# A 64-tile tower kernel: mirrored lags added in flight by accumulating gathers, row statistics and the LoRA scale on ScalarE, the power spectrum on VectorE, and the next tile's transposes behind the up product

## The chip, the cores and the metric

The kernel runs on one core of a Trainium2 chip. Time is device microseconds of one execution. The kernel before takes 2235.45 us (median of three runs, 2233.57 to 2239.88). The profile comes from a further execution of its own, which took 2227.65 us, of which the trace spans 2225.9 us.

## What is computed

The input is 64 matrices of 128 x 64 complex numbers; the output is 64 tiles of 128 rows and 1024 columns. Three stages follow each other:

```python
h = _L0_tok_ref(log_dt, Lambda, x, 1024)       # einsum of x with exp(dt*Lambda*pos): (64, 128, 1024)
h = h + _L0_attn_ref(_layernorm(h))            # below
h = h + _L0_ffn_ref(_layernorm(h), W_org, lora_down, lora_up, lora_keys, Wq)

# attention by autocorrelation
f = rfft(xh); corr = irfft(f * conj(f))
weights, delay = top_k(corr, 6)                # int(log(1024)) = 6
tmp_corr = softmax(weights)
out = sum over the six of x rolled by delay, times tmp_corr

# ffn
base = x @ W_org.T
q = x.mean(axis=1) @ Wq.T; coeffs = softmax(q @ lora_keys.T / sqrt(128))     # 8 experts
delta = sum over e of coeffs[e] * (x @ lora_down[e]) @ lora_up[e]            # rank 64 each
```

The autocorrelation is symmetric: lag d and lag 1024 - d have the same value. The six largest are therefore lag 0, and in the usual case two pairs of a lag and its mirror and one lag of a third pair. Lag 512 is its own mirror and has no partner; where it is among the first two, the third best takes the free places.

## The kernel before

`tables` and `generate` make the first stage and write it to DRAM (`k_rows`). They do not change; the third function, `tower`, starts about 270 us into the trace and does the rest, one tile of 128 x 1024 per step.

A step handles several tiles at once, each at another stage. In the code `has(r, u, off)` guards the work on tile 2r + u + off, so in step u: tile u+4 is loaded, tile u+3 is normalised and folded (`xn`, `evn`, `odd`, `fo`, `fh`), tile u+2 goes through the transform, the squares, the inverse transform and the search for lags, tile u+1 gets its rolled copies added and its second layer norm, and tile u goes through the products of the ffn and is stored. Each engine runs its own program in a fixed order, and semaphores tie the programs together; `upto(engine, name, r, u, off)` waits until `name` has been counted for tile u + off.

The places that matter here, with the lines of the profile:

- VectorE (DVE) finds the three best lags of tile u+2 (L1029 to L1048), builds the five nonzero lags and their values by multiplications and additions on tiny tiles, and raises `vals_ready`.
- GpSimd (POOL) waits for that, adds the row bases (`idx`, L840), and issues five indirect DMAs (L843), one for each lag: each fetches 128 rows of 4 KB from `k_twice`, where every row stands twice end to end, into its own buffer `gb[:, s]`.
- In the next step VectorE adds each buffer with its weight to `part_sum` (L959, four times) and to `x2` (L963, the last). The last one raises `x2_ready`. The buffers are then free and the next `idx` may be used.
- VectorE also makes the statistics of both layer norms (`stats`, L942 to L949: of `kt` for tile u+3, of `x2` for tile u+1), scales the down product with the expert weights (L1000, `hs`), and splits float32 tiles into a float16 high and low part (`fh`, `ph`, `hh`, `xT`).
- GpSimd adds the two squares of the spectrum (L816, `pw`), folds the odd part (L820 to L827) and takes the power -1/2 for both norms.
- ScalarE (ACT) normalises (L857, L904), squares (L862), makes the high parts, and copies the transposed tile out of PSUM (L917, eight with an accumulated sum), then starts `part_sum` with the unrolled tile (L926).
- TensorE (PE) runs, in this order: forward transform of tile u+2 (L1123), the small mean product (L1154), down product of tile u (L1099), the first quarter of the base product (L1106), inverse transform of tile u+2 (L1131), the rest of the base product (L1106), transposes of tile u+1 (L1137), LoRA up product of tile u (L1114).
- SyncE (SP) issues the plain DMAs and the three DMA transposes of a step in a fixed order: load of `kt`, store of `out`, transpose of `ph`, two copies of `kt` to `k_twice` (which wait for `x2_ready`), transpose of `hh`, transpose of `fh`, load of `kb`.

The functions that the change touches:

## Time and profile before

| | |
|---|---|
| median of three runs | 2235.45 us |
| the profiled execution | 2227.65 us |
| span of its trace | 2225.9 us |
| mean granted TensorE clock | 0.942 |
| PE busy | 1863.2 us (84%) |
| DVE busy | 1747.2 us (78%) |
| ACT busy | 880.3 us (40%) |
| POOL busy | 896.4 us (40%) |
| DMA: indirect gathers (q0) | 23.1% of 16 engines' span |
| DMA: everything SP issues (q1) | 44.8% |

The busy columns say who works, not who is waited for: no engine is full, and two are near 80%. The chain that ended last and the waits tell what a step is made of. Each row of a timeline gives start, duration, engine and line, and in brackets how long the engine sat idle before it and for whom.

### The profile page before, as it was taken

Reading aid. Unit: us, or ns where it says so; the run is one execution under the profiler, and the core shown is the slowest. Engines: PE = TensorE matmul, PEld = TensorE weight load, DVE = VectorE, ACT = ScalarE, POOL = GpSimd, SP = SyncE. Lnnn points to the kernel's source line nnn. Section 1 sums busy time; section 2 is a strip of 40 time slices with the busy share of each in tenths; the row PEclk is TensorE's granted clock in tenths of the full one; section 3 lists DMA queues with packets and bytes.
Section 4 is the critical chain, followed back from the end, with each engine's and each line's share of the span. In section 5 each row is a group of like instructions: output and inputs, shape, how many; then the busy total and the mean of one; then the engine's idle time right before and its main releaser. Section 6 shows DMA issues by size and latency. Waiting matters only on the chain.

```text
span 2225.9 us, 32317 instructions
## 1 busy us (share of the span) xinstructions
PE 1863.2 (84%) x9620; PEld 1031.6 (46%) x9620; DVE 1747.2 (78%) x3520; ACT 880.3 (40%) x2395; POOL 896.4 (40%) x913
## 2 busy tenths in 40 slices
PE   0477526999999999999998999999998999989999
PEld 0355413444444444444444454444444444444444
DVE  8999657788777778878877778878787777877873
ACT  6799733333333333333333333333333333333331
POOL 3000044444444444444444444444444444444431
PEclk9988857999999999999999999999999999999999
DMA  5377775677777766677777776667676776666662
GB/s 211 99 220 218 213 262 156 211 217 226 220 209 226 220 204 206 206 214 217 226 218 211 224 217 201 207 211 217 217 226 206 223 223 209 206 204 209 216 189 86
DMA packets 388360, 461.93 MB, mean 208 GB/s; under 512 B 280560, under 2 KB 280944, under 8 KB 388208
## 3 DMA queue, kind: packets, MB, share of 16 engines
q1 hardware_dynamic: 342256, 293.86, 44.8%
q0 software_dynamic: 46080, 167.79, 23.1%
q8 instruction: 10, 0.16, 0.0%
q14 instruction: 14, 0.11, 0.0%
HBM read 260.25 MB, written 134.22 MB: 177 GB/s over the span
## 4 chain that ended last, share of the span: by engine, by line
DMA 24%; DVE 19%; DVEq 18%; issue 11%; PE 6%; POOL 4%; POOLq 3%; ACT 1%; ACTq 0%; SPq 0%
DMA gb<-k_twice,idx 23%; DVE part_sum L959 5%; DVEq L960 4%; DVEq L1021 4%; PE acc L1106 4%; POOL gb L843 4%; POOLq L841 3%; DVEq L1008 3%; DVE ph L993 3%; DVE st L942 2%; DVEq L944 2%; DVE m L1029 2%; DVEq L1033 2%; DMA pT<-ph 1%; DVE fo L1012 1%
## 5 line engine op out<-in xcount | busy, mean ns | idle before, releaser
L1106 PE MATMUL acc<-w,xT 128*128 128x512 f16 x3072 | 709.6, 389 | 0.0
L1106 PEld LDWEIGHTS acc<-w,xT 128*128 128x128 f16 x3072 | 309.4, 101 | 371.7 <-issue 34.2
L959 DVE SCALAR_TENSOR_TENSOR part_sum<-gb,wfac,part_sum 128x1024 f32<-128x1024 f32 x256 | 377.3, 1474 | 131.0 <-DMA gb<-k_twice,idx 127.0
L843 POOL DMA_INDIRECT gb<-k_twice,idx x320 | 314.9, 984 | 154.2 <-issue 154.2
L1114 PE MATMUL acc<-u,hT 128*128 128x512 f16 x1536 | 342.0, 379 | 0.0
L1099 PE MATMUL hps<-d,xT 128*128 128x512 f16 x1536 | 341.9, 379 | 0.0
L1131 PE MATMUL fe<-inv,pT 128*128 128x258 f16 x768 | 129.0, 334 | 177.9 <-DMA pT<-ph 177.9
L1123 PE MATMUL fe<-fwd,foT 128*128 128x256 f16 x1536 | 185.4, 279 | 52.9 <-DMA foT<-fh 52.9
L1099 PEld LDWEIGHTS hps<-d,xT 128*128 128x128 f16 x1536 | 150.9, 101 | 166.5 <-issue 0.3
L1114 PEld LDWEIGHTS acc<-u,hT 128*128 128x128 f16 x1536 | 150.3, 98 | 167.1
L830 POOL TENSOR_TENSOR n<-c,mhalf 128x1 f32<-128x1 f32 x64 | 35.2, 550 | 468.9 <-DVEq L949 468.9
L857 ACT ACTIVATE xn<-kt,n 128x1024 f32<-128x1024 f32 x64 | 79.4, 1241 | 300.4 <-POOL n L810 300.4
L582 PE MATMUL ps_k<-wav,wp 128*128 128x256 f32 x512 | 136.6, 433 | 71.6 <-DVE wp L566 71.6
L1123 PEld LDWEIGHTS fe<-fwd,foT 128*128 128x128 f16 x1536 | 153.1, 100 | 89.1 <-issue 50.1
L1131 PEld LDWEIGHTS fe<-inv,pT 128*128 128x128 f16 x768 | 84.3, 115 | 228.9 <-issue 207.3
L917 ACT ACTIVATE xT<-tr 128x128 f16<-128x128 f32 x512 | 133.6, 292 | 114.5 <-PE acc L1106 99.3
L1080 DVE TENSOR_TENSOR xT<-tr,xT 128x512 f16<-128x512 f32 x128 | 88.5, 692 | 109.1 <-ACT xT L917 109.0
L877 ACT ACTIVATE hh<-hs 128x512 f16<-128x512 f32 x64 | 40.3, 630 | 327.7 <-DVE hs L1000 327.7
L840 POOL TENSOR_TENSOR idx<-lag,rowbase 128x5 uint32<-128x5 uint32 x64 | 75.6, 1180 | 221.2 <-DVEq L1048 221.2
L816 POOL TENSOR_TENSOR pw<-sq 128x512 f32<-128x512 f32 x64 | 96.4, 1507 | 155.4 <-ACT sq L862 155.4
L904 ACT ACTIVATE x2n<-x,n 128x1024 f32<-128x1024 f32 x64 | 79.4, 1240 | 200.7 <-POOL n L832 200.7
L582 PEld LDWEIGHTS ps_k<-wav,wp 128*128 128x128 f32 x512 | 111.4, 220 | 96.6 <-ACT kst L522 42.4
(180 smaller groups left out, 2643.2 us busy)
## 6 DMA issues: line engine op xcount, KB each, us to landing
k_twice<-kt SPq DMA_DIRECT2D x128, 512.0 KB, 3.6
k_rows<-kst SPq DMA_DIRECT2D x64, 512.0 KB, 6.4
kt<-k_rows SPq DMA_DIRECT2D x64, 512.0 KB, 10.3
kb<-k_rows SPq DMA_DIRECT2D x64, 512.0 KB, 8.3
out<-x SPq DMA_DIRECT2D x64, 512.0 KB, 9.4
gb<-k_twice,idx POOLq DMA_INDIRECT x320, 8.8
wa<-in_w_re SPq DMA_DIRECT2D x16, 256.0 KB, 2.8
wb<-in_w_im SPq DMA_DIRECT2D x16, 256.0 KB, 3.0
```

The lines of the kernel that those rows point to most:

```text
L582: last = nc.tensor.matmul(ps[:, j, q * PART:(q + 1) * PART], wp[:, u, j, 2 * q:2 * q + 2].rearrange("p a c -> p (a c)"), wav[:, u, j], sta ...
L816: G.tensor_tensor(pw[:, :], sq[:, 0], sq[:, 1], ALU.add).then_inc(S["p_ready"], 1)
L843: G.indirect_dma_start(gb[:, s], None, twice[u % 2], bass.IndirectOffsetOnAxis(ap=idx[:, s:s + 1], axis=0)).then_inc(gathered[s], 16)
L917: last = A(xT[:, t, 0, c], tr[:, b, (c % 4) * P:(c % 4 + 1) * P], ACT.Copy, accum_out=xsum[:, c:c + 1])
L959: stt(part_sum[:, :], gb[:, s], wf[:, t, s:s + 1], part_sum[:, :], ALU.mult, ALU.add)
L960: dve.drain()
L1021: dve.drain()
L1099: m = mm(hps[:, :], x[:, a, c], d16[:, b, c], start=first, stop=last)
L1106: m = mm(acc[:, o], x[:, a, c], w16[:, b, c, o * 512:(o + 1) * 512], start=c == 0 and (a, b) == (0, 0), stop=False, skip_group_check=True)
L1114: m = mm(acc[:, o], hT[:, a, c], u16[:, b, c, o * 512:(o + 1) * 512], start=False, stop=c == RC - 1 and a == 1, skip_group_check=True)
L1123: m = mm(fe[:, part // 2, (part % 2) * Q:(part % 2 + 1) * Q], foT[:, a, 2 * part + c], fwd[:, b, 2 * part + c], start=c == 0 and (a, b) == ...
L1131: m = mm(fe[:, part, 0:MS], pT[:, a, 2 * part + c], inv[:, b, 2 * part + c], start=c == 0 and (a, b) == (0, 0), stop=c == 1 and a == 1)
```

## The change

Six things are done at once.

1. **Gathers.** Three gathers go out as before, for the lags 0 to 2. The mirrored lags are then gathered with `compute_op=ALU.add` into buffers 0 and 1: the DMA adds the fetched row to what lies in the buffer. Each of the two is issued when its first gather has landed (`landed`, a wait of POOL). A lag and its mirror share one weight, so VectorE adds three buffers instead of five, in the order 2, 0, 1. `x2_ready` comes with buffer 1. POOL's drain behind `idx` is replaced by a semaphore.
2. **Lags.** The selection is written with `copy_predicated` and another set of tiny operations; the weights are made for four values, and the sum of the exponentials counts two of them twice.
3. **Statistics of the first norm.** VectorE's `stats(kt, ...)` is gone. ScalarE sweeps the tile twice (a Copy and a Square with bias, each with an accumulated sum; `rows`), and POOL makes mean, variance and the power from them (`scale1`), for tile u+4 now, behind the second norm's two operations and ahead of `idx`.
4. **LoRA scale.** VectorE makes eight coefficients (`coef`), and ScalarE scales the down product with eight activations of 128 x 64.
5. **Power spectrum.** VectorE adds the two squares, POOL no longer does.
6. **Order.** TensorE does the transposes of tile u+1 behind the up product of tile u. ScalarE starts `part_sum` ahead of its eight copies, and `xn` moves behind the high part of `ph`.

TensorE, one step of the loop, before (`tr<-ident,x2n` are the transposes, `acc<-u,hT` the up product, `acc<-w,xT` the base product, `fe` the two transforms):

```order
L1123 MATMUL fe<-fwd,foT 128x256 x24
L1154 MATMUL mean<-sc,mean_of 128x8
L1099 MATMUL hps<-d,xT 128x512 x24
L1106 MATMUL acc<-w,xT 128x512 x12
L1131 MATMUL fe<-inv,pT 128x258 x12
L1106 MATMUL acc<-w,xT 128x512 x36
L1137 MATMUL tr<-ident,x2n 128x128 x8
L1114 MATMUL acc<-u,hT 128x512 x24
```

and the same step of TensorE in the changed kernel:

```order
L1160 MATMUL fe<-fwd,foT 128x256 x24
L1191 MATMUL mean<-sc,mean_of 128x8
L1136 MATMUL hps<-d,xT 128x512 x24
L1143 MATMUL acc<-w,xT 128x512 x12
L1168 MATMUL fe<-inv,pT 128x258 x12
L1143 MATMUL acc<-w,xT 128x512 x36
L1151 MATMUL acc<-u,hT 128x512 x24
L1174 MATMUL tr<-ident,x2n 128x128 x8
```

Ahead of the mean product of the next step there now stands only the forward transform behind the transposes; the up product stood there too.

POOL, the end of a step, before (`n` are the norm factors, `idx` the addresses of the gathers):

```order
L827 TENSOR_TENSOR fo<-odd 128x256
L830 TENSOR_TENSOR n<-c,mhalf 128x1 [waits stats2]
L832 TENSOR_TENSOR n<-c,n 128x1 [waits rstd2]
L840 TENSOR_TENSOR idx<-lag,rowbase 128x5 [waits vals_ready,x2_ready,doubled1]
L843 DMA gb<-k_twice,idx 128x1024 x5
```

and POOL at the same place in the changed kernel:

```order
L847 TENSOR_TENSOR n<-c,n 128x1 [waits rstd2]
L717 REGISTER_ALU
L812 TENSOR_TENSOR c<-rows,per 128x1 [waits row_sum]
L814 TENSOR_TENSOR share<-rows,per 128x1 [waits row_squares]
L816 TENSOR_TENSOR c<-share,per 128x1 [waits share1]
L819 TENSOR_TENSOR n<-c,mhalf 128x1 [waits kept1,stats1]
L821 TENSOR_TENSOR n<-c,n 128x1 [waits rstd1]
L857 TENSOR_TENSOR idx<-lag,rowbase 128x5 [waits vals_ready,x2_ready,doubled1]
L862 DMA gb<-k_twice,idx 128x1024 [waits idx_ready]
L862 DMA gb<-k_twice,idx 128x1024 x2
L867 DMA gb<-k_twice,idx 128x1024 [waits gathered0]
L867 DMA gb<-k_twice,idx 128x1024 [waits gathered1]
```

Five small operations and a wait for ScalarE now stand ahead of `idx`, and two waits for gathers stand between the third DMA and the last.

The diff, cut to its core:

```diff
-GATHERS = 5
+GATHERS = 3
+LAGS = 5
...
+            def scale1(r, u, off):
+                a = (u + off) % 2
+                upto(pool, "row_sum", r, u, off)
+                G.tensor_tensor(c1[:, a, 1:2], rows1[:, 0:1], per[:, 0:1], ALU.mult).then_inc(S["mean1"], 1)
+                upto(pool, "row_squares", r, u, off)
+                G.tensor_tensor(share[:, :], rows1[:, 1:2], per[:, 1:2], ALU.mult).then_inc(S["share1"], 1)
+                upto(pool, "share1", r, u, off)
+                G.tensor_tensor(c1[:, a, 0:1], share[:, :], per[:, 2:3], ALU.add).then_inc(S["stats1"], 1)
...
+                    for s in range(2):
+                        landed(s, r, u)
+                        pool.sem_inc(may_gather, 1)
+                        G.indirect_dma_start(gb[:, s], None, twice[u % 2],
+                                             bass.IndirectOffsetOnAxis(ap=idx[:, 3 + s:4 + s], axis=0),
+                                             compute_op=ALU.add).then_inc(mirrored[s], 16)
...
+            def rows(r, u, off):
+                a = (u + off) % 2
+                dma_upto(act, k_loaded, r, u, off)
+                A(swept[:, :], kt[:, a], ACT.Copy, accum_out=rows1[:, 0:1]).then_inc(S["row_sum"], 1)
+                upto(act, "mean1", r, u, off)
+                A(swept[:, :], kt[:, a], ACT.Square, bias=c1[:, a, 1:2], accum_out=rows1[:, 1:2])\
+                    .then_inc(S["row_squares"], 1)
...
+                    upto(act, "h_lo", r, u, -1)
+                    upto(act, "coef_ready", r, u, 0)
+                    upto(act, "down_done", r, u, 0)
+                    for e in range(E):
+                        last = A(hs[:, e * R:(e + 1) * R], hps[:, e * R:(e + 1) * R], ACT.Copy, scale=coef[:, e:e + 1])
+                    last.then_inc(S["hs_ready"], 1)
...
             def step(r, u):
-                if has(r, u, 3):
-                    a = (u + 3) % 2
-                    dma_upto(dve, k_loaded, r, u, 3)
-                    stats(kt[:, a], st, mv, c1[:, a], "stats1")
...
+                if has(r, u, 2):
+
+                    upto(dve, "sq_done", r, u, 2)
+                    V.tensor_tensor(pw[:, :], sq[:, 0], sq[:, 1], ALU.add).then_inc(S["p_ready"], 1)
+                    V.tensor_copy(nk[:, :], n1[:, u % 2]).then_inc(S["kept1"], 1)
                 if has(r, u, 1):
                     upto(dve, "acc0_done", r, u, 1)
-                    gather_sum(r, u, (0, 1))
+                    gather_sum(r, u, 2)
...
-                if has(r, u, 1):
-                    upto(pe, "xT_lo", r, u, 0, 2)
-                    upto(pe, "x2n_ready", r, u, 1)
-                    transposes(tr_flat, x2n[:, :], 8).then_inc(S["t3_done"], 1)
                 if has(r, u, 0):
                     upto(pe, "h_turned", r, u, 0, 16)
...
                     m.then_inc(S["acc_done"], 1)
+                if has(r, u, 1):
+                    upto(pe, "xT_lo", r, u, 0, 2)
+                    upto(pe, "x2n_ready", r, u, 1)
+                    transposes(tr_flat, x2n[:, :], 8).then_inc(S["t3_done"], 1)
```

## Rows read from the trace of the kernel before

**Rows 1.** The page, section 4: the last chain's shares of the span, by line.
```profile
DMA gb<-k_twice,idx 23%; DVE part_sum L959 5%; DVEq L960 4%; DVEq L1021 4%; PE acc L1106 4%; POOL gb L843 4%; POOLq L841 3%; DVEq L1008 3%; DVE ph L993 3%; DVE st L942 2%; DVEq L944 2%; DVE m L1029 2%; DVEq L1033 2%; DMA pT<-ph 1%; DVE fo L1012 1%
```

**Rows 2.** The instructions of line L840: count, durations, first and last start.
```profile
L840 POOL TENSOR_TENSOR idx<-lag,rowbase x64: 193/1196/1197, 316.1 to 2169.4; 128x5 uint32<-128x5 uint32 x64
```

**Rows 3.** The last chain around one step: start us, us, what.
```profile
1026.24 1.22 POOLq L841
...
1028.66 1.04 POOL gb L843
...
1031.25 8.44 DMA gb<-k_twice,idx
1039.71 1.93 DVE part_sum L959
...
1055.24 1.22 POOLq L841
```

**Rows 4.** Windows of the step: length, busy by engine, PEclk, DMA share, GB/s.
```profile
1037.00:1040.00 3.00, 3.00 (x16) 1.35 (x15) 1.82 (x4) 1.80 (x4) 1.97 (x2) 1.00 1.00 365
...
1026.20:1055.20 29.00, 27.20 (x150) 14.54 (x149) 23.35 (x53) 10.17 (x29) 12.75 (x14) 1.00 0.73 217
```

**Rows 5.** TensorE's timeline, parts of one step.
```profile
1086.14 1.04 PE L1137 MATMUL tr<-ident,x2n 128*128 128x128 f32 x8
1087.01 5.34 PE L1114 MATMUL acc<-u,hT 128*128 128x512 f16 x24
1092.19 2.78 PE L1123 MATMUL fe<-fwd,foT 128*128 128x256 f16 x24
...
1104.37 1.49 PE L1131 MATMUL fe<-inv,pT 128*128 128x258 f16 x12 [1.49 <-DMA pT<-ph]
...
1113.46 1.04 PE L1137 MATMUL tr<-ident,x2n 128*128 128x128 f32 x8
```

**Rows 6.** Groups by line and form: xcount, busy us, mean ns, idle before.
```profile
L1131 PE MATMUL fe<-inv,pT 128*128 128x258 f16 x768 | 129.0, 334 | 177.9 <-DMA pT<-ph 177.9
...
L959 DVE SCALAR_TENSOR_TENSOR part_sum<-gb,wfac,part_sum 128x1024 f32<-128x1024 f32 x256 | 377.3, 1474 | 131.0 <-DMA gb<-k_twice,idx 127.0 <-issue 0.2
...
L1000 DVE SCALAR_TENSOR_TENSOR hs<-hps,soft,ex 128x512 f32<-128x512 f32 x64 | 48.1, 751 | 15.5 <-issue 12.2 <-PE hps L1099 3.2
...
L857 ACT ACTIVATE xn<-kt,n 128x1024 f32<-128x1024 f32 x64 | 79.4, 1241 | 300.4 <-POOL n L810 300.4
...
L531 ACT ACTIVATE pr<-wb,s2b 128x64 f32<-128x64 f32 x512 | 123.8, 336 | 14.7 <-DVE s2b L548 14.7
```

**Rows 7.** That step's gathers, issue to landing: first, second, third, fifth.
```profile
DMA to landing us min/median/max: 6.3/6.3/6.3
...
DMA to landing us min/median/max: 6.7/6.7/6.7
...
DMA to landing us min/median/max: 8.4/8.4/8.4
...
DMA to landing us min/median/max: 11.0/11.0/11.0
```

**Rows 8.** VectorE's timeline: statistics of `kt`, output addition, last addition, `sc`.
```profile
1032.32 0.68 DVE L942 BATCH_NORM_STATS2 st<-kt 128x6 f32<-128x512 f32 x1
...
1034.38 1.28 DVE L975 SCALAR_TENSOR_TENSOR x<-acc,scale,x 128x1024 f32<-128x1024 f32 x1
...
1047.73 1.28 DVE L963 SCALAR_TENSOR_TENSOR x<-gb,wfac,part_sum 128x1024 f32<-128x1024 f32 x1
...
1090.42 0.22 DVE L1087 TENSOR_REDUCE sc<-xkq 128x8 f32<-128x64 f32 x1
```

**Rows 9.** DMA queue of the gathers, 900 to 1400 us: packets, MB, share.
```profile
q0 software_dynamic: 12240, 44.57, 27.6%
```

**Rows 10.** POOL's timeline: the second norm's last operation.
```profile
1051.71 0.19 POOL L832 TENSOR_TENSOR n<-c,n 128x1 f32<-128x1 f32 x1
```

**Rows 11.** The page, section 6: the transpose of `ph`, median us to landing.
```profile
pT<-ph SPq DMA_TRANSPOSE x64, 3.1
```

More of the change, by code:

```diff
@@ L634, in tower @@
         ex8 = sb("ex8", [P, E])
+        coef = sb("coef", [P, E])
         soft = sb("soft", [P, 4])
-        st = sb("st", [P, 12])
-        mv = sb("mv", [P, 2])
+        swept = sb("swept", [P, L], F16)
+        rows1 = sb("rows1", [P, 2])
+        share = sb("share", [P, 1])
+        per = sb("per", [P, 3])
         st2 = sb("st2", [P, 12])
@@ L817, in step, with landed @@
+            def landed(s, r, u):
+                if isinstance(r, int):
+                    pool.wait_ge(gathered[s], 16 * (2 * r + u + 3))
+                else:
+                    pool.wait_ge(gathered[s], r * 32 + 16 * (u + 3))
+            def step(r, u):
+                if at(r, u, FIRST):
+                    scale1(r, u, 3)
                 if has(r, u, 3):
@@ L832, in step @@
                     G.tensor_tensor(n2[:, 1:2], c2[:, 1:2], n2[:, 0:1], ALU.mult).then_inc(S["norm2"], 1)
+                if has(r, u, 4):
+                    scale1(r, u, 4)
                 if has(r, u, 2):
@@ L898, in step @@
                     A(u16[:, 0], up_st[:, :, :], ACT.Copy, scale=scale[:, 2:3]).then_inc(up_hi, 1)
+                if has(r, u, 4):
+                    rows(r, u, 4)
                 if has(r, u, 1):
@@ L1037, in step @@
[L1037 to L1043 removed]
+                    V.max_index(i8[:, :], best[:, 1], cb[:, 1:HALF + 1])
@@ L1044, in step @@
+                    V.tensor_copy(pick[:, 1, 0:3], best[:, 1, 0:3])
+                    V.tensor_copy(pick[:, 1, 3:4], cb[:, 0:1])
                     ts(nv0[:, :], cb[:, 0:1], -1.0)
                     dve.drain()
-                    stt(lag[:, 3:5], own[:, :], mir[:, 2:3], keep[:, 0:2], ALU.mult, ALU.add)
-                    stt(val[:, 3:5], own[:, :], m8[:, 2:3], keep[:, 2:4], ALU.mult, ALU.add)
+                    ts(own[:, :], i8[:, 0:2], float(HALF - 1), None, ALU.is_equal)
+                    V.tensor_copy(best[:, 0, 0:3], i8[:, 0:3])
@@ new lines, in step @@
+                    V.tensor_copy(pick[:, 0, 0:3], i8[:, 0:3])
+                    dve.drain()
+                    V.copy_predicated(pick[:, :, 0:2], own[:, :].unsqueeze(1).broadcast_to([P, 2, 2]),
+                                      best[:, :, 2:3].broadcast_to([P, 2, 2]))
+                    V.copy_predicated(pick[:, :, 2], own[:, 0:1].broadcast_to([P, 2]), best[:, :, 0])
+                    dve.drain()
+                    V.copy_predicated(pick[:, :, 2], own[:, 1:2].broadcast_to([P, 2]), best[:, :, 1])
```

166 lines of the change are left out of this document (74 added, 92 removed).

## The prediction, as it was put on record

> **What bounds the kernel now.** I read the last chain first. Its shares [rows 1] say that no engine sets the time: 23% is waiting for a gather to land, some 20% is VectorE's many lines, TensorE's largest has 4%. A chain made of one transfer and one engine over and over is a loop, so next I look for its period and what closes it. `idx` runs 64 times from 316.1 to 2169.4 us, a mean of 29.4 us from one to the next [rows 2]. In the step I follow it is 29.0 (1026.24 to 1055.24) [rows 3]. The loop: `idx`, the issues, the landing of the third gather (starts 1031.25, lands 8.4 later), and from 1039.71 on VectorE without a pause until the next `idx` at 1055.24. So 13.5 us belong to POOL and the DMA and 15.5 to VectorE. In between VectorE did 23.35 us of work in 29.0 [rows 4].
>
> Two others are nearly as long, and both matter once the loop shrinks. TensorE: from transposes to transposes 27.32 us, with 1.49 of them idle before the inverse transform [rows 5], so 25.8 of work. It waits 177.9 us in all at that place, 2.8 a step [rows 6]: it is paced, not pacing. The DMA engines: share 0.73 over the step, but 1.00 from 1037 to 1040, in the middle of the gathers [rows 4]. That shows in the landings: the first three take 6.3, 6.7 and 8.4 us and the fifth 11.0 [rows 7]. They start at 1028.66, then 1.35 and three times 1.24 apart (the third at 1031.25 [rows 3]), so counted from `idx` they land at 8.7, 10.5, 13.4 and, the fifth, 18.5. From the second on one lands every 2.7 us or so. That is a queue, not a latency.
>
> **The change, part by part.** All times of the new loop count from the start of `idx`.
>
> VectorE loses the statistics of `kt` (1032.32 to 1034.38, 2.1 us [rows 8]), two of five additions (1474 ns mean each, 2.9) and `hs` (0.75) [rows 6]. It gains the sum of squares, the same size as `hs` and so 0.7 us, and some 0.6 of tiny operations. Net 4.5 us: its work falls from 23.35 to about 19. It no longer sets the loop by its amount. I count the new index code like the old, with 0.3 us either way.
>
> The gathers now stand twice in series. Three go out; the first lands at 8.7 as before. The fourth may go at 8.8, the fifth behind the second's landing at 10.5, so at 10.6. Only then does the last addition run. It and all that follows up to the next `idx` took from 1047.73 to 1055.24, 7.5 us [rows 8, 3], and those instructions stay in the same order. So the new loop is: landing of the fifth + 7.5 + what POOL adds.
>
> The fifth's landing is the unknown: no accumulating transfer is in this trace. Floor: issued at 10.6 with the best latency of the burst, 6.3, it lands at 16.9; the old fifth landed at 18.5 with the same bytes in the queue, and I take that as the practical floor. Above: to add into a buffer the DMA must read the buffer too, another 512 KB each. The gathers' queue has 27.6% of 500 us for 85 gathers (12,240 packets, 144 each) [rows 9], 1.6 us of all 16 engines per 512 KB. Two full second reads are 3.2 us, and since the engines are full there, they are not hidden: 21.7. I take half the way, 20.1, for no row is nearer to either end. So 18.5 to 21.7 are the ends, and a price beyond, one more transfer each, would be 24.9.
>
> POOL ahead of `idx`: the second norm's last operation ends at 1051.90 [rows 10]. Then come the mean (0.2), ScalarE's Square over 1024 columns (1.24 as `xn` [rows 6], and an estimated 0.2 to read its sum), two small operations (0.2 to 0.5 each), the power and a product (0.8 together). That ends at 1054.9 at best and 1055.6 if each small operation costs 0.5, against 1055.24. I take 0.2, ends 0 and 0.5. Loop: 20.1 + 7.5 + 0.2 = 27.8, or 1.2 less than 29.0.
>
> TensorE's reordering. Before, the transposes ended at 1087.01, and the sum `sc` that the mean product waits for was done at 1090.64 [rows 5, 8], 3.6 us later, hidden by the up product (5.2) and the forward transform. Now only the transform, 2.8, stands over it: about 1.0 us of new wait a step. TensorE's own loop becomes 25.8 + 1.0 = 26.8 plus what is left of the wait for `pT`. From `sc` on TensorE has the mean, the down product and the first quarter of the base product before it needs `pT`: from the transform's end at 1094.97 to 1102.88, 7.9 us [rows 5]. VectorE needs from the same point the output addition (1.28 [rows 8]), the maximum (0.4), the squares' sum (0.7), the addition of buffer 2 (1.4, over ScalarE's high part), the coefficients (0.4) and the low part (0.9), 5.1 in all by the sizes of [rows 6]; the transpose lands 3.1 later [rows 11], with 0.2 of handovers 8.4. So 0.5 us of wait stay, and 1.2 where buffer 2, landing at 13.4, is late: TensorE's loop 27.3 to 28.0. It is level with the gather loop; neither gives the other much room. In return the second norm's `x2n` has 5.2 us more time, which ScalarE's two sweeps need.
>
> ScalarE gains two sweeps (2.9 us) and eight scalings (336 ns at most each [rows 6], 2.7), and stood at 10.17 of 29.0 [rows 4]: 16 of 28, not a bound. Its scaling makes `hs` some 2 us later than VectorE did. On VectorE the low part of `hh` stands ahead of the last addition, so what is late there holds up the loop: nothing if `hh` is there before the fifth gather, 0.7 (one operation of `hs`'s size) if it comes with it, all 2 us if nothing covers it. I take 0.1 a step, since the landing covers most of it.
>
> Ends of the program: the last tiles have no transform to hide `xT` (about 3.6 us twice) and a slower `hs`; the first three tiles get their statistics through two engines. I add 8 us.
>
> Sum: 62 steps x (-1.2 + 0.1) = -68, + 8 = -60. The profiled execution goes from 2227.65 to about 2168. The median of the runs shown is 7.8 above the profiled one, so the forecast for the median is 2175.
>
> **A rule against the change.** The landings above show a queue that is full while the gathers run, 2.7 us a transfer. The Trainium skill, page "Collectives: The Full Stack", section "The bandwidth ceiling: the fold count and why AG ≠ RS ≠ AR", says that an add inside the DMA costs nothing in arithmetic but needs two source reads on the same ring, and so halves the rate. No row here shows an accumulate; by that rule the whole 3.2 us would be paid. That is the third rival below.
>
> **The rivals.**
> - Forecast A: the extra read is half hidden, loop 27.9 with `hh`'s 0.1, 2175. For it: TensorE's loop, worked out apart, comes to 27.3 to 28.0 too.
> - B: the extra read is hidden, the fifth lands at 18.5 or before, and TensorE's 27.3 becomes the bound. -1.7 x 62 + 8 = -97: 2138. For it: a busy share counts a transfer's waiting too, so there may be room beside full engines. With no wait left for `pT` at all (26.8) it would be 2107. Against it: the share of 1.00.
> - C, slower: both accumulating gathers pay the second read in full. The fifth lands at 21.7, the loop is 29.4 (+0.4) or, with POOL's 0.5, 29.7 (+0.7): 25 to 43 us, and the 8 of the ends: 2268 to 2286. The place is POOL's last gather before `x2_ready`; it decides from a landing at 21.3 on, that is, when the fifth takes over 10.7 us from its issue, as the old fifth did (11.0). At 24.9 it would be 2466, to which I give little.
> - D: the fifth lands at about 21.2 and the loop only changes its parts; no change. Also here: the change does not do what it says, because VectorE's stall moves from the third gather to the last.
>
> **How the numbers follow.** A 0.40, B 0.22, C 0.30, D 0.08. A's own range is 2138 to 2218 (TensorE's loop of 27.3 below, a landing at 20.8 above). Within 0.3%, 7 us, a measurement of this kernel can't tell a change from none. Faster: A and B, 0.62. Same: D, 0.08. Slower: C, 0.30. For 8 in 10 the range reaches from B's 2100 into C at 2278, and leaves out the far part of C and some of B.
>
> **What would show it.** The fifth gather, from issue to landing: about 9.5 us says A, 8 or less says B, 11 or more says C. The wait of VectorE for gathers should go to the last addition, and the first, of buffer 2, should wait under 1 us. The mean period of `idx` should be 28.3, 1.1 below the 29.4. TensorE should show a new wait of about 1 us ahead of the mean product and less than 1.5 ahead of the inverse transform. POOL's wait ahead of `idx` should nearly vanish. VectorE's busy time should fall by some 280 us with the total not following it. What would make me wrong: an accumulating transfer that costs far from 1.5 plain ones, or a wait of ScalarE (in order: two sweeps ahead of `x2n`) that reaches the transposes.

## The result, and the profile after

The changed kernel is slower. Its median is 2334.95 us (four runs, 2327.44 to 2338.75) against 2234.51 before (four runs, 2227.67 to 2239.88): a ratio of 1.0447, 95% interval 1.0407 to 1.0487. The forecast of 2175 missed, and so did its range, which ended at 2278. The profiled execution took 2336.95 us, its span is 2335.1, its mean granted TensorE clock 0.937.

The page of the kernel after: busy times, the gathers' queue, the chain, and the groups that wait most (busy, mean ns | idle before, releaser).

```profile
PE 1885.3 (81%) x9620; PEld 1033.1 (44%) x9620; DVE 1526.0 (65%) x3264; ACT 1139.2 (49%) x3163; POOL 847.3 (36%) x1044
...
q0 software_dynamic: 46080, 167.79, 29.3%
...
PE 33%; DMA 20%; DVE 15%; DVEq 7%; ACT 5%; issue 4%; POOL 3%; ACTq 0%; POOLq 0%; SPq 0%
PE acc L1143 16%; DMA pT<-ph 12%; PE acc L1151 10%; DMA gb<-k_twice,idx 8%; PE fe L1168 5%; DVE part_sum L1002 4%; ACT xT L968 4%; DVEq L1042 2%; POOL gb L862 2%; PE tr L1174 2%; DVE x L1014 2%; DVE ph L1037 1%; DVEq L1055 1%; DVEq L1003 1%; DVE xT L1117 1%
...
L867 POOL DMA_INDIRECT gb<-k_twice,idx x128 | 202.1, 1579 | 372.1 <-DMA gb<-k_twice,idx 358.4
L1168 PE MATMUL fe<-inv,pT 128*128 128x258 f16 x768 | 135.1, 345 | 205.2 <-DMA pT<-ph 205.2
...
L1002 DVE SCALAR_TENSOR_TENSOR part_sum<-gb,wfac,part_sum 128x1024 f32<-128x1024 f32 x128 | 164.9, 1288 | 20.9 <-DMA gb<-k_twice,idx 20.6
...
L1117 DVE TENSOR_TENSOR xT<-tr,xT 128x512 f16<-128x512 f32 x128 | 88.5, 692 | 518.4 <-ACT xT L968 518.4
L1160 PE MATMUL fe<-fwd,foT 128*128 128x256 f16 x1536 | 185.7, 279 | 55.5 <-DMA foT<-fh 55.3
```

VectorE lost 221 us of work. Its wait for gathers at the additions to `part_sum` fell from 127 us [rows 6] to 20.6, and the gathers' share of the chain from 23% [rows 1] to 8%. But the transpose of `ph`, 1% of the chain before [rows 1], is now 12%, and TensorE waits 205.2 us for it instead of 177.9 [rows 6].

The largest new wait of TensorE stands ahead of the mean product. This is its line in the list of waits after (us in total, times, longest), and these are two lines of the page of before:

```profile
PE mean L1191 <- DVE sc L1124: 57.4, 59, 3.6
```

```profile
L1080 DVE TENSOR_TENSOR xT<-tr,xT 128x512 f16<-128x512 f32 x128 | 88.5, 692 | 109.1 <-ACT xT L917 109.0
...
L1123 PE MATMUL fe<-fwd,foT 128*128 128x256 f16 x1536 | 185.4, 279 | 52.9 <-DMA foT<-fh 52.9
```

TensorE's account of the 109 us by which the span grew closes: 57.4 ahead of the mean product, 27.3 more for `pT`, 2.6 more for `foT`, and 22.1 more of busy time (1885.3 against 1863.2) for the same 9620 matmuls. VectorE, in contrast, now waits 518.4 us for the copies `xT` that follow the transposes, where it waited 109.0. The round that closes the loop now leads through TensorE: transposes, copies `xT`, VectorE's work up to the low part of `ph`, the DMA transpose of `ph`, the inverse transform, the rest of the base product, the up product, and the transposes again. The largest shares of the last chain above lie on it (`acc` L1143 16%, `pT` 12%, `acc` L1151 10%).

The line of `idx` in the kernel after (durations, first and last start):

```profile
L857 POOL TENSOR_TENSOR idx<-lag,rowbase x64: 193/1197/1199, 321.1 to 2267.0; 128x5 uint32<-128x5 uint32 x64
```

The mean period is 1945.9 / 63 = 30.89 us, 1.47 above the 29.42 of before [rows 2]. Over 63 periods that is 93 of the 109 us by which the span grew; 5 lie ahead of the first `idx` and 11.6 behind the last. So the loss is in the loop.

TensorE's timeline after, two steps: start, duration, and in brackets the idle time.

```profile
1009.17 1.04 PE L1174 MATMUL tr<-ident,x2n 128*128 128x128 f32 x8
...
1013.81 0.36 PE L1191 MATMUL mean<-sc,mean_of 128*128 128x8 f32 x2 [0.98 <-DVE sc L1124]
...
1023.24 1.49 PE L1168 MATMUL fe<-inv,pT 128*128 128x258 f16 x12 [1.29 <-DMA pT<-ph]
1024.57 7.93 PE L1143 MATMUL acc<-w,xT 128*128 128x512 f16 x36
...
1037.52 1.04 PE L1174 MATMUL tr<-ident,x2n 128*128 128x128 f32 x8
...
1054.93 2.59 PE L1168 MATMUL fe<-inv,pT 128*128 128x258 f16 x12 [4.69 <-DMA pT<-ph]
1057.31 8.54 PE L1143 MATMUL acc<-w,xT 128*128 128x512 f16 x36
...
1070.87 1.04 PE L1174 MATMUL tr<-ident,x2n 128*128 128x128 f32 x8
```

The first step takes 28.35 us and has a wait of 1.29 ahead of the inverse transform. The second takes 33.35 and has 4.69, and behind that wait the same twelve matmuls take 2.59 instead of 1.49 and the same 36 take 8.54 instead of 7.93. Their mean is 30.85, the period. The clock in that second step (windows: length, busy by engine, PEclk, DMA share, GB/s):

```profile
1050.00:1055.00 5.00, 0.31 (x3) 0.10 (x2) 3.87 (x6) 1.35 (x2) 0.04 (x1) 1.00 0.92 123
1055.00:1057.30 2.30, 2.30 (x12) 1.62 (x12) 1.84 (x6) 0.00 (x0) 0.11 (x1) 0.53 0.58 232
1057.30:1062.00 4.70, 4.70 (x21) 2.02 (x19) 3.36 (x16) 3.84 (x7) 1.94 (x7) 0.87 0.61 166
```

TensorE is idle for 4.7 of five microseconds; in the next stretch the granted clock is 0.53, near the lower level of 1.2 GHz. The wait costs 4.7 and what follows it another 1.7.

The step after the one that the prediction read in the kernel before is such a long one too (timeline of before, continuing [rows 5]):

```profile
1133.46 2.48 PE L1131 MATMUL fe<-inv,pT 128*128 128x258 f16 x12 [3.25 <-DMA pT<-ph]
1135.73 8.66 PE L1106 MATMUL acc<-w,xT 128*128 128x512 f16 x36
1144.22 1.04 PE L1137 MATMUL tr<-ident,x2n 128*128 128x128 f32 x8
```

27.32 us for the first [rows 5], 30.76 for the second. The prediction took the short one for TensorE's loop. Counted on the timeline from 600 to 1950 us, where "slow" is an inverse transform of over 2 us against 1.49:

| kernel | slow inverses | wait ahead of the slow ones, mean | of the others |
|---|---|---|---|
| before | 18 of 46 | 3.6 us | 1.9 us |
| after | 24 of 43 | 4.2 us | 1.5 us |

How the wait came about, in the last chain of the kernel after around the long step (start, us, what):

```profile
1031.01 1.21 POOL idx L857
...
1035.67 9.04 DMA gb<-k_twice,idx
...
1044.73 1.28 DVE part_sum L1002
...
1046.65 1.69 DVEq L1042
...
1048.42 6.37 DMA pT<-ph
...
1054.93 2.59 PE fe L1168 x12
```

The third gather lands at 13.7 after `idx` (13.4 was forecast), the addition and the low part of `ph` follow (VectorE takes 6.3 us from `sc` to its end where 5.1 were worked out, for the coefficients took 1.29 in this step and not 0.4), the transpose is issued at 1048.42, and then it takes 6.4 us and not the 3.1 of [rows 11]. What runs beside it are the two accumulating gathers (POOL's timeline):

```profile
1041.38 1.57 POOL L867 DMA_INDIRECT gb<-k_twice,idx  x1 [4.76 <-DMA gb<-k_twice,idx]
1043.91 2.02 POOL L867 DMA_INDIRECT gb<-k_twice,idx  x1 [0.96 <-DMA gb<-k_twice,idx]
```

The second of them is issued 12.9 us after `idx` and lands 9.8 later. Over the whole trace the transpose's landing times are these (min, median, max; before it was 3.0/3.1/3.8):

```profile
DMA to landing us min/median/max: 3.1/5.7/7.3
```

### The profile page after: what moved, and what is told of

Read it like the earlier page. It is cut to its first block, busy times and chain, and to the rows that moved or that the text cites. A ratio compares the mean times of both kernels' runs of the same rounds, so it can differ in the third digit from the quotient of the medians.

```text
span 2335.1 us, 32704 instructions
## 1 busy us (share of the span) xinstructions
PE 1885.3 (81%) x9620; PEld 1033.1 (44%) x9620; DVE 1526.0 (65%) x3264; ACT 1139.2 (49%) x3163; POOL 847.3 (36%) x1044
## 3 DMA queue, kind: packets, MB, share of 16 engines
q0 software_dynamic: 46080, 167.79, 29.3%
## 4 chain that ended last, share of the span: by engine, by line
PE 33%; DMA 20%; DVE 15%; DVEq 7%; ACT 5%; issue 4%; POOL 3%; ACTq 0%; POOLq 0%; SPq 0%
PE acc L1143 16%; DMA pT<-ph 12%; PE acc L1151 10%; DMA gb<-k_twice,idx 8%; PE fe L1168 5%; DVE part_sum L1002 4%; ACT xT L968 4%; DVEq L1042 2%; POOL gb L862 2%; PE tr L1174 2%; DVE x L1014 2%; DVE ph L1037 1%; DVEq L1055 1%; DVEq L1003 1%; DVE xT L1117 1%
## 5 line engine op out<-in xcount | busy, mean ns | idle before, releaser
L1143 PE MATMUL acc<-w,xT 128*128 128x512 f16 x3072 | 707.3, 388 | 0.0
L1143 PEld LDWEIGHTS acc<-w,xT 128*128 128x128 f16 x3072 | 308.5, 100 | 370.2 <-issue 30.7
L1117 DVE TENSOR_TENSOR xT<-tr,xT 128x512 f16<-128x512 f32 x128 | 88.5, 692 | 518.4 <-ACT xT L968 518.4
L1151 PE MATMUL acc<-u,hT 128*128 128x512 f16 x1536 | 342.0, 379 | 0.0
L867 POOL DMA_INDIRECT gb<-k_twice,idx x128 | 202.1, 1579 | 372.1 <-DMA gb<-k_twice,idx 358.4
L1168 PE MATMUL fe<-inv,pT 128*128 128x258 f16 x768 | 135.1, 345 | 205.2 <-DMA pT<-ph 205.2
L968 ACT ACTIVATE xT<-tr 128x128 f16<-128x128 f32 x512 | 133.5, 291 | 331.5 <-PE tr L1174 331.5
L862 POOL DMA_INDIRECT gb<-k_twice,idx x192 | 197.3, 1028 | 92.3 <-POOL idx L857 52.1
L1160 PE MATMUL fe<-fwd,foT 128*128 128x256 f16 x1536 | 185.7, 279 | 55.5 <-DMA foT<-fh 55.3
L1151 PEld LDWEIGHTS acc<-u,hT 128*128 128x128 f16 x1536 | 150.3, 98 | 181.2
L1002 DVE SCALAR_TENSOR_TENSOR part_sum<-gb,wfac,part_sum 128x1024 f32<-128x1024 f32 x128 | 164.9, 1288 | 20.9 <-DMA gb<-k_twice,idx 20.6
L914 ACT ACTIVATE hs<-hps,coef 128x64 f32<-128x64 f32 x512 | 112.0, 330 | 119.9 <-PE hps L1136 88.7
L958 ACT ACTIVATE part_sum<-kb,wfac 128x1024 f32<-128x1024 f32 x64 | 79.4, 1240 | 139.4 <-issue 75.1
L835 POOL TENSOR_TENSOR odd<-xn 128x511 f32<-128x511 f32 x64 | 101.0, 1579 | 116.8 <-ACT xn L907 116.5
L929 ACT ACTIVATE osb<-fe 128x257 f32<-128x257 f32 x64 | 24.8, 387 | 232.6 <-PE fe L1168 232.6
```

The source lines that it names most:

```text
L862: G.indirect_dma_start(gb[:, s], None, twice[u % 2], bass.IndirectOffsetOnAxis(ap=idx[:, s:s + 1], axis=0)).then_inc(gathered[s], 16)
L867: G.indirect_dma_start(gb[:, s], None, twice[u % 2], bass.IndirectOffsetOnAxis(ap=idx[:, 3 + s:4 + s], axis=0), compute_op=ALU.add).then_i ...
L914: last = A(hs[:, e * R:(e + 1) * R], hps[:, e * R:(e + 1) * R], ACT.Copy, scale=coef[:, e:e + 1])
L968: last = A(xT[:, t, 0, c], tr[:, b, (c % 4) * P:(c % 4 + 1) * P], ACT.Copy, accum_out=xsum[:, c:c + 1])
L1002: stt(part_sum[:, :], gb[:, s], wf[:, t, s:s + 1], part_sum[:, :], ALU.mult, ALU.add)
L1117: V.tensor_tensor(xT[:, t, 1, 4 * b:4 * b + 4].rearrange("p c h -> p (c h)"), tr[:, b], xT[:, t, 0, 4 * b:4 * b + 4].rearrange("p c h -> p ...
```

## The experiments

Theory 1, once I had the traces: TensorE's own loop sets the time; the add in the DMA slows the transpose of `ph` beside it, and the new order of TensorE adds to a loop that was already full. Its rival in the expectations, Theory 2: the two gathers in series set the time. Two more rivals: one of the two edits alone costs the 100 us, or the rest of the change (sweeps, eight scalings, POOL's five operations) does. Times are medians; before is 2232 to 2235 in each comparison. Of the fifteen times only five lie in one of the ranges written down beforehand: the mirrored gathers plain with either order, the five plain gathers with the old order, both low parts early on the kernel before, and the last version, with `fh` early and the start of the sum last. What the runs show is therefore read from the waits in their traces, beside the times.

**The square of the two edits.** TensorE's order put back:

```diff
                     base(x, range(BACK_AT, IC)).then_inc(S["base_done"], 1)
+                if has(r, u, 1):
+                    ...
+                    transposes(tr_flat, x2n[:, :], 8).then_inc(S["t3_done"], 1)
                 if has(r, u, 0):
...
-                if has(r, u, 1):
-                    ...
-                    transposes(tr_flat, x2n[:, :], 8).then_inc(S["t3_done"], 1)
```

> The changed kernel with TensorE's order as before: transposes of the next tile ahead of the up product. Theory 1 (TensorE's own loop of 30.9 us sets the time: a wait of 1.0 us for sc ahead of the mean product, and 3.3 us for pT, which lands 5.6 us after its issue instead of 3.2): the wait ahead of the mean product goes, VectorE and ScalarE have xT 5 us earlier, pT is issued some 1 us earlier; 29.0 to 30.0 us a step, 2215 to 2280 us. Theory 2 (the two gathers in series set the time, idx to the fifth's landing 22.8 us + 8.2 behind it): the order does not matter, 2320 to 2340 us.

Measured 2282.52, ratio 1.0227 [1.0197, 1.0258]: 52 us come back, to just above Theory 1's range; Theory 2 had the order not matter. The transpose of `ph` still lands in 5.5 (median), and TensorE still waits 211.2 us for it: what went is the wait ahead of the mean product.

The mirrored gathers plain, everything else of the change kept (they overwrite the first ones, so two of the five lags are missing from the output):

```diff
-                                             bass.IndirectOffsetOnAxis(ap=idx[:, 3 + s:4 + s], axis=0),
-                                             compute_op=ALU.add).then_inc(mirrored[s], 16)
+                                             bass.IndirectOffsetOnAxis(ap=idx[:, 3 + s:4 + s], axis=0)).then_inc(mirrored[s], 16)
```

> The changed kernel with the two mirrored gathers as plain ones, into the same buffers at the same places: the first two lags are overwritten by their mirrors, so two lags are missing from the sum. It takes away the second read of the accumulate and nothing else. Theory 1 with contention (pT lands late because the accumulates fill the DMA engines): pT lands in 4 to 4.8 us, the issue of a mirrored gather falls from 1.57 us to 0.95; 2270 to 2310 us. Theory 1 without (any transfer beside pT slows it, plain or not): pT still 5.6, 2325 to 2340. Theory 2: the fifth lands 1 to 2 us earlier, 29.5 us a step, 2240 to 2270 us.

Measured 2243.54, ratio 1.0028 [1.0007, 1.005]: 91 us come back, with the same transfers, waits and order, and only the add gone. The queue, the issue and the wait of that kernel:

```profile
q0 software_dynamic: 46080, 167.79, 22.7%
...
L1167 PE MATMUL fe<-inv,pT 128*128 128x258 f16 x768 | 113.0, 305 | 135.0 <-DMA pT<-ph 134.7
...
L867 POOL DMA_INDIRECT gb<-k_twice,idx x128 | 123.3, 963 | 422.1 <-DMA gb<-k_twice,idx 420.5
```

The bytes are the same 167.79 MB; the share falls from 29.3% to 22.7%, the issue from 1579 to 963 ns, the wait for `pT` from 205 to 135 us, its landing from 5.7 to 3.6.

The time is better than Theory 1's range and lies in that of Theory 2, and the accumulating gathers' median landing does fall too, from 8.4 to 6.1 us. The time alone does not decide between the two; the waits do. VectorE's wait for gathers was small with the add (20.6 at `part_sum` and 19.0 at the last addition) and is larger without it (59.5 and none), while TensorE waits 70 us less for `pT`, 15 less ahead of the mean product and 18 more for `foT`, and is busy 26 us less.

Both at once (two lags missing again):

> The changed kernel with plain mirrored gathers (two lags missing from the sum, as in e2) and the transposes ahead of the up product: the fourth corner of a square with the changed kernel (2335), e1 (2282) and e2 (2244). If the add and the order cost apart: 2335 - 53 - 91 = 2190 us. If both act through the one wait for pT, they overlap: 2220 to 2245 us.

Measured 2228.74, ratio 0.9976 [0.9954, 0.9998]; `pT` lands in 3.1. The square in us:

| | new order | old order |
|---|---|---|
| added in the DMA | 2335 | 2283 |
| not added | 2244 | 2229 |

The add costs 91 with the new order and 54 with the old; the order costs 52 with the add and 15 without. Together 106, and the two overlap by 38: each is worth most where the other is there. TensorE's idle and busy time in the four traces say where that comes from (us; idle ahead of the mean product, the inverse and the forward transform):

| | mean | `pT` | `foT` | busy | span |
|---|---|---|---|---|---|
| added, new order | 57.5 | 205.2 | 55.5 | 1885.3 | 2335.1 |
| added, old order | 0.0 | 211.2 | 49.0 | 1881.8 | 2274.2 |
| not added, new order | 43.0 | 135.0 | 73.9 | 1858.9 | 2243.0 |
| not added, old order | 0.0 | 159.6 | 73.6 | 1859.9 | 2227.3 |

The time of the last corner lies in the range that I had given for both acting through the one wait for `pT`, but the table shows that they do not act through one wait. The new order puts its wait ahead of the mean product. Without the add, 25 us of it are given back at `pT`; with it, only 6. By the spans the overlap is 45 us: 19 of them lie at `pT`, 15 at the mean product, 6 at `foT`, and 4.5 in busy time, so the clock has a small part in it. Why the wait for `pT` gives so little back beside accumulating gathers stays open.

**Each of the two alone on the kernel before.** The order alone:

> The kernel before with the transposes behind the up product and nothing else. If the hidden xT work (3.6 us behind the transposes) costs what the forward transform no longer covers, TensorE's loop is 25.8 + 1.0 + its wait for pT, and VectorE, which sets the time here, waits for xT some 4 us more a step: +1.5 to +4 us a step, 2330 to 2480 us. If VectorE's wait is made up elsewhere (its wait for the third gather, 1 to 2 us a step, goes): 2240 to 2280 us.

Measured 2528.41, ratio 1.1316 [1.129, 1.1342], above both ranges. TensorE's timeline of it:

```profile
1001.83 1.04 PE L1137 MATMUL tr<-ident,x2n 128*128 128x128 f32 x8
...
1019.29 2.74 PE L1131 MATMUL fe<-inv,pT 128*128 128x258 f16 x12 [4.68 <-DMA pT<-ph]
1021.82 9.00 PE L1106 MATMUL acc<-w,xT 128*128 128x512 f16 x36
...
1035.84 1.04 PE L1137 MATMUL tr<-ident,x2n 128*128 128x128 f32 x8
```

Here every one of 40 steps waits 4.7 to 5.1 us and every inverse is slow: 34.0 us a step, with `pT` landing in 3.1 each time. The transpose is issued late instead: ScalarE's copies of `xT` now come behind the transposes at the end of TensorE's step, and `part_sum`'s start, which VectorE's first additions need, stands behind them in the old order of ScalarE. The change had moved that start ahead; how much that move is worth is measured below.

Accumulating gathers alone, with the waits for them on POOL and the selection of lags that they need:

```diff
-GATHERS = 5
+GATHERS = 3
...
+                    for s in range(2):
+                        landed(s, r, u)
...
+                                             compute_op=ALU.add).then_inc(mirrored[s], 16)
```

> The kernel before with the accumulating gathers, the selection of lags that they need, and nothing else: statistics of kt, hs on VectorE, squares added on POOL, TensorE's order as before. If the accumulate is the loss by itself (2.7 us of DMA time a step and pT at 5.6 us, with POOL's fold held up behind its two waits): 30.5 to 32 us a step, 2310 to 2400 us. Rival (the accumulate costs only together with the work that was moved beside it; alone it takes two additions off VectorE, which sets the time before): 28.5 to 29.4 us a step, 2190 to 2240 us.

Measured 2422.05, ratio 1.0825 [1.0789, 1.086], above both ranges. POOL's timeline:

```profile
1043.96 0.95 POOL L851 DMA_INDIRECT gb<-k_twice,idx  x1 [0.30 <-issue]
1050.52 1.57 POOL L856 DMA_INDIRECT gb<-k_twice,idx  x1 [5.61 <-issue]
1052.39 1.55 POOL L856 DMA_INDIRECT gb<-k_twice,idx  x1 [0.30 <-issue]
1053.40 1.69 POOL L814 TENSOR_TENSOR n<-c,mhalf 128x1 f32<-128x1 f32 x1
...
1057.72 1.26 POOL L822 TENSOR_TENSOR pw<-sq 128x512 f32<-128x512 f32 x1 [2.36 <-ACT sq L876]
```

The norm and the power spectrum of before are POOL's, and now stand behind a wait for a gather. The inverse waits 315.2 us for `pT` although that lands in 3.1. The changed kernel with the old order on TensorE has the same waiting gathers and takes 2283. So the rest of the change is what makes them bearable, not an extra; that it is the spectrum on VectorE and the first norm's factors ahead of `idx` that do it, I read from this timeline, and no run takes them one by one.

**What the rest of the change is worth.** Five plain gathers and five additions in the changed kernel, everything else kept, with the new order and with the old:

```diff
-GATHERS = 3
+GATHERS = 5
...
-                    for s in range(2):
-                        landed(s, r, u)
...
-                    gather_sum(r, u, 2)
+                    gather_sum(r, u, (0, 1))
```

> The changed kernel with five plain gathers in one burst and five additions on VectorE; statistics, LoRA scale, power spectrum and TensorE's order as changed. Theory 1 with contention: the last gather lands at 18 us and pT has fewer transfers beside it; pT 3.5 to 4.5 us, wait ahead of the mean stays 1.0; 28.0 to 29.3 us a step, 2150 to 2230 us. Theory 1 without contention (order alone is at fault): 30 us and more, 2290 to 2340. Theory 2: the series of gathers is gone and with it the loss, 2100 to 2200.

> The changed kernel with five plain gathers and the transposes ahead of the up product: what is left of the change are the statistics and the LoRA scale on ScalarE, the squares on VectorE, the selection. If accumulate and order were the loss and the rest is a gain (VectorE 2 us a step lighter in the loop of the third gather): 26.8 to 28.3 us a step, 2080 to 2175 us. Rival (the rest gains nothing, since another wait takes its place, foT or POOL's fold late behind xn): 2220 to 2260 us.

Measured 2261.31, ratio 1.0118 [1.0095, 1.0141] with the new order, and 2233.10, ratio 0.9995 [0.9978, 1.0013] with the old. The first lies between the ranges stated for it, the second in that of the rival. So with plain gathers and the old order, what is left of the change (statistics, scale, spectrum, selection, the early start of `part_sum`) changes nothing measurable: VectorE has 90 us less to do than before (1657.6 of 1747.2), and the time stays. The chain by line, and a wait, of the version with the old order:

```profile
DVE part_sum L997 13%; DMA foT<-fh 12%; PE fe L1157 7%; PE acc L1140 5%; DVEq L998 4%; DVEq L1052 4%; DMA gb<-k_twice,idx 4%; PE acc L1148 3%; ACT sq L884 3%; DVE fh L1083 2%; DVE evn L1037 2%; DVE coef L972 2%; DMA pT<-ph 2%; DVE i L1063 2%; DVE best L1060 2%
...
L1157 PE MATMUL fe<-fwd,foT 128*128 128x256 f16 x1536 | 188.0, 281 | 122.0 <-DMA foT<-fh 122.0
```

What was won is waited for in another place: `foT`, whose source `fh` VectorE finishes only behind the search for lags, right as `idx` sends the gathers off.

**Issuing the transpose earlier.** If the transpose is slow because of where it is in the traffic, an earlier issue should help. The low part of `ph` ahead of buffer 2's addition, in the changed kernel and in the one with the old order:

```diff
-                if has(r, u, 1):
-                    upto(dve, "acc0_done", r, u, 1)
-                    gather_sum(r, u, 2)
...
                     V.tensor_tensor(ph[:, 1], pw[:, :], ph[:, 0], ALU.subtract).then_inc(S["p_lo"], 1)
+                if has(r, u, 1):
+                    upto(dve, "acc0_done", r, u, 1)
+                    gather_sum(r, u, 2)
```

> The changed kernel with ph's low part ahead of the addition of buffer 2 on VectorE, so pT is issued some 1.4 to 2 us earlier. If the wait for pT is what TensorE's loop ends with: 1 to 2 us a step, 2210 to 2275 us, and less of the loss of clock behind the wait. If the series of gathers or xT holds the loop: 2315 to 2340 us.

> The same with the transposes ahead of the up product. If TensorE's loop was the bound in the changed kernel with its order undone (2282): 2190 to 2250 us, about the kernel before. If by then the two gathers in series bound it (fifth landing 21 to 22 us behind idx, and 8 us of VectorE): no gain, 2270 to 2290 us.

Measured 2347.55, ratio 1.0503 [1.0471, 1.0536], and 2298.72, ratio 1.0302 [1.0257, 1.0348]: both slightly slower than without the edit and above the ranges. In the first the median landing grows from 5.7 to 6.9 us, and TensorE's wait stays at 205.5:

```profile
DMA to landing us min/median/max: 3.0/6.9/11.0
```

Counted from `idx`, the transpose goes out at 16.4 us instead of 17.7 and has landed at 23.5 instead of 23.4 (medians of 43 steps from 600 to 1950 us): it lands when the gathers let it. The same edit with five plain gathers and the old order:

> The kernel of e6 with ph's low part ahead of the first two additions alone, so that pT is issued some 2.6 us earlier. TensorE's wait for pT goes (138 us), but if foT holds the loop the time stays: 2215 to 2240 us. If pT held it: 2130 to 2180 us.

Measured 2267.58, ratio 1.0147 [1.0122, 1.0172], `pT` landing in 5.6 where it was 3.1. So plain gathers do it too, if the transpose is issued into them. The 34 us that this version loses are not a wait for `pT`, though: that falls from 138 to 111 us. The time is above both ranges. TensorE now waits 56.7 us for `x2n` ahead of its transposes, where it waited 4.2; VectorE's additions, now behind the low part of `ph`, take 397 us instead of 360.

**The other transpose.** With five plain gathers and the old order, the low part of `fh` ahead of the search, so that its transpose leaves before the gathers:

```diff
+                if has(r, u, 3):
+                    upto(dve, "fold_hi", r, u, 3)
+                    V.tensor_tensor(fh[:, 1], fo[:, :, :].rearrange("p a b -> p (a b)"), fh[:, 0], ALU.subtract)\
+                        .then_inc(S["fold_lo"], 1)
                 if has(r, u, 2):
...
-                if has(r, u, 3):
-                    upto(dve, "fold_hi", r, u, 3)
-                    V.tensor_tensor(fh[:, 1], fo[:, :, :].rearrange("p a b -> p (a b)"), fh[:, 0], ALU.subtract)\
-                        .then_inc(S["fold_lo"], 1)
```

> The kernel of e6 with fh's low part ahead of the search alone. If foT is what holds e6: 28.0 to 28.8 us a step, 2150 to 2200 us. If the 1.2 us by which idx is later cost as much as foT gives: 2220 to 2245 us.

Measured 2214.49, ratio 0.9918 [0.9891, 0.9945]. `foT` lands in 4.6 instead of 6.0, and TensorE's wait for it falls from 122.0 to 38.8 us. The time lies between the two ranges, and only 19 us come back of the 83: the wait for `pT` grows from 138 to 166 us, and TensorE is busy 25 us longer. With the low part of `ph` early as well, and then both on the kernel before:

> The kernel of e6 (2233 us: five plain gathers, transposes ahead of the up product, the rest of the change) with two moves on VectorE: ph's low part ahead of the additions of buffers 0 and 1, and fh's low part ahead of the search for lags, so that the transpose of fh is issued some 6 us earlier. If e6 ends with the wait for foT (122 us of TensorE's idle time, landing 6.0 us) and for pT (138 us): both shrink to under 60 us and the step falls towards TensorE's 25.8 us of work: 26.3 to 27.5 us, 2050 to 2130 us. Rival (the loop of the gathers takes over at once, 18.5 us to the fifth landing and 8.7 behind it): 2150 to 2200 us.

> The kernel before with the two moves of e9 and nothing of the change. If the loop of the third gather and VectorE's 23 us of work set the time before, its wait for pT goes without a gain, and fh's low part adds 1.2 us ahead of idx: 2230 to 2290 us. If TensorE's wait for pT (2.8 us a step) was part of the bound: 2150 to 2220 us.

Measured 2223.90, ratio 0.9953 [0.9937, 0.9969], `pT` landing in 6.5, where 2150 to 2200 had been the less hopeful range; and 2262.52, ratio 1.0114 [1.008, 1.0148], with 216.5 us of wait for `pT`. The first is 9 us slower than with `fh` alone. On the kernel before the two moves were only tried together, so which of them costs there is not shown.

**The start of the sum.** ScalarE's `part_sum` (and with it the release of `kb`, whose load SyncE sends next) put back behind the eight copies, in the changed kernel and in the best one so far:

```diff
-                    A(part_sum[:, :], kb[:, :], ACT.Identity, scale=wf[:, t, 3:4], bias=wf[:, t, 4:5])\
-                        .then_inc(S["acc0_done"], 1)
...
                         last.then_inc(S["xT_hi"], 1)
+                    ...
+                    A(part_sum[:, :], kb[:, :], ACT.Identity, scale=wf[:, t, 3:4], bias=wf[:, t, 4:5])\
+                        .then_inc(S["acc0_done"], 1)
```

> The changed kernel with ScalarE's order of two steps as before: the start of part_sum (acc0_done) behind the eight copies of xT, so that SP issues the loads of kb and kt some 4 to 7 us later. If the first gathers are late (7.8 and 8.9 us to land against 6.6 and 7.0 before) because these loads now go out with them: they land in 6.6 and 7.1 again, the fifth is issued 1.2 us or more earlier. Whether the time falls: 2290 to 2325 us if the loads' share was worth it, 2335 to 2370 if the loads then fall together with pT's transpose.

> The kernel of e10 (2214 us: five plain gathers, transposes ahead, fh's low part early) with the same order of ScalarE. The same question without accumulates: first gather 7.6 to 6.6 us. 2190 to 2212 us if the gathers gain, 2215 to 2250 us if kb and kt then lie beside pT.

Measured 2395.37, ratio 1.0719 [1.0693, 1.0745], and 2206.68, ratio 0.9891 [0.985, 0.9932]. The median gather lands in 7.2 us instead of 8.6 in the first and in 7.9 instead of 9.4 in the second. So the early start of the sum, and by my reading the `kb` load that it releases, had slowed the gathers. With the transposes late, putting it back still costs 60 us: the start of the sum then stands behind copies for which ScalarE waits 590.5 us instead of 331.5, as in the order-only kernel. A group of the first of the two:

```profile
L960 ACT ACTIVATE xT<-tr 128x128 f16<-128x128 f32 x512 | 133.5, 291 | 590.5 <-issue 574.6
```

The time of the first is above both its ranges, that of the second in the lower of its two. With transposes early it costs nothing; the gain of 8 us over the kernel with `fh` early alone is within the two intervals. That version (changed statistics, scale and spectrum; five plain gathers; old order on TensorE; `fh` early; start of the sum last) is the best that was run: 1.1% faster than before by the ratio, and 5.5% faster than the changed kernel by the medians.

## Why the prediction was wrong

**The step that failed: TensorE's loop.** It was put at 27.3 to 28.0 us, level with the gather loop that the sum was made from; it is 30.9, and by the last chain and by the run with the order put back it sets the time. It failed in three terms.

- The base. 25.8 of work and 1.49 of wait were read from one step [rows 5]. The next step has 3.25 and slow matmuls, 30.76 in all, and long waits of 2.9 us and more come in 21 of 46 steps, mostly every second one. So TensorE's mean loop is the 29.4 of the whole, with its wait of 2.8 and its slow matmuls. The forecast let that wait shrink to 0.5 to 1.2 while the 1.0 us ahead of the mean product was added; in the trace after, the 1.0 came and the wait did not shrink (57.4 and 205.2 us). Added to 29.4, the 1.0 gives 30.4. This is the largest of the three. The conclusion "it is paced, not pacing" rested on that, and with it the room that the gather loop was to shrink into. The mean of the waits was on the same page, 2.8 a step [rows 6], and was not put into the sum of this loop.
- The landing of `pT`. 3.1 was taken from [rows 11], from a trace in which plain gathers had mostly landed when it ran. After, two heavier gathers are issued 7.0 and 4.5 us ahead of it, and it takes 5.7. Of my 0.5 to 1.2 us of wait, corrected for the 6.4 of the step shown, 3.8 to 4.5 come out; 4.69 was measured. Over the whole trace that wait is 3.2 a step, where less than 1.5 was forecast and 2.8 was there before.
- The clock. A longer wait here is followed by matmuls at the lower clock, some 1.7 us. I had no term for it. 24 of 43 steps have it instead of 18 of 46; at 1.7 us that is 0.3 us a step, some 18 of the 100 us, near the 22.1 by which TensorE's busy time grew.

**The gather loop.** "Issued at 10.6, lands at 20.1" came out as 12.9 and 22.7. From issue to landing it took 9.8 in this step, near the 9.5 forecast, so my test by that number (11 or more says C) would have pointed to A. The error was ahead of it: the first three gathers take 7.6, 8.7 and 9.0 us instead of 6.3, 6.7 and 8.4 [rows 7], in part because the sum is started earlier (with its start put back they land in 7.0 instead of 8.7, medians), and an accumulating issue holds POOL for 1.57 us and not 0.95. By its own formula the loop is then 22.7 + 7.5 + 0.2 = 30.4. So rival C had the right side, and the right place in part; its price, 2286, was too low since it kept the issue at 10.6 and knew nothing of `pT`. Both loops are near 31 us in the step shown: VectorE waits 0.94 there for the fifth gather, TensorE 4.69 for `pT`. Over the whole trace VectorE waits 39.6 us for gathers, and TensorE 205 for `pT` and 57 for `sc`.

**The add.** Of the 500 us from 900 on the gathers' queue takes 34.5% with 80 gathers: 172.5 us, less 48 plain ones at 1.62 leaves 3.0 us for each accumulating one. That is 1.8 plain ones, where the forecast had 1.5 and C two. The Trainium skill, page "Collectives: The Full Stack", section "The bandwidth ceiling: the fold count and why AG ≠ RS ≠ AR", says of a reduce-scatter that the two source reads of the add halve its rate. The 1.8 of this trace comes near that, and the experiment that took only the add away shows that the price is real in time: 91 us.

**What was right.** The wait ahead of the mean product: about 1 us forecast, 0.98 in the step shown, 57.4 us in 59 steps. It was right as a term and is the largest part of the loss; it was added to a loop taken too short. The third gather's landing (13.4, 13.7). POOL's wait ahead of `idx` nearly vanished: 221 us before, 18.6 after. VectorE's additions wait under 1 us. The busy time of VectorE fell by 221 us, where 280 were forecast. The ends were put at 8 us and are 16.6.

## What to carry to other kernels

Before a loop is called paced, read at least two of its steps one after the other and the group's mean wait: a step that alternates with a longer one says nothing of the period. A wait that is added to such a loop is added to its mean and not to its shortest step. A landing time belongs to the traffic in which it was read; when a change moves or thickens transfers, every small transfer beside them must be priced anew, above all one that an engine waits for on the loop. Trading two additions of VectorE for two adds in the DMA pays only if the DMA engines have room at that moment, and it puts a wait on the queue that issues them.

## What the hardware showed

- An indirect DMA that adds takes 3.0 us of all 16 engines for 512 KB instead of 1.6, and 1.58 us of POOL to issue instead of 0.96 (the same kernel with and without the add).
- A DMA transpose of 3.1 us takes 5.6 to 7.3 (medians) when it is issued into running gathers, and issuing it 1.3 us earlier does not make it land sooner (23.5 us behind `idx` against 23.4).
- After idle times of 3.6, 4.2 and 4.9 us (means of the slow steps of before, of after and of the order alone) TensorE's next twelve matmuls took 2.1 to 2.7 us instead of 1.49, with a granted clock of 0.53 in the window shown (near the lower of its two levels). It is no plain matter of the wait: with the start of the sum put back, 15 steps of 42 had a fast inverse behind a mean wait of 3.1 us. What exactly decides it was not tried; keeping TensorE busy in that wait with other matmuls wasn't either.
- `idx`, five integers a partition on POOL, takes 1197 ns in most kernels here and 193 ns in those where VectorE's subtraction for `fh` no longer starts beside it. This is the line of it in the kernel with `fh` early:

```profile
L857 POOL TENSOR_TENSOR idx<-lag,rowbase x64: 192/193/195, 321.5 to 2154.7; 128x5 uint32<-128x5 uint32 x64
```

Still open: what makes the steps alternate, and why the new order's wait is given back at `pT` beside plain gathers and hardly beside accumulating ones.
